# Output projection of the sequence before, moved behind the second gate and up products

## The diff under test

On TensorE the projection of b-1 is issued behind the second gate and up products of b, instead of ahead of them, so it stands next to the key transposes and the scores. On VectorE the second silu of b comes ahead of the residual of b-1. All work, buffers and semaphores stay.

```diff
@@ VectorE, body of b
                 silu(b, 0)
                 gated(b, 0)
+                silu(b, 1)
                 if b > 0:
                     residual(b - 1, ps_o, slice(0, T), b)
-                silu(b, 1)
                 masked(b)
                 gated(b, 1)
@@ TensorE, body of b
                     gate_up(b, 0)
                     if b > 0:
                         down(b - 1, 2, out_parts(b - 1))
-                        project(b - 1, out_parts(b - 1))
                     pe.wait_ge(q_ready, b + 1)
                     pe.wait_ge(k_ready, b + 1)
                     gate_up(b, 1)
+                    if b > 0:
+                        project(b - 1, out_parts(b - 1))
                     for n in range(LB):
                         mm = nc.tensor.transpose(ps_t[:, part(n)], kT[p][:, part(n)], identity[:])
```

## What the kernel has to compute

```python
# x: 8 sequences x 512 tokens x 128 features, float32; decay mask per block of 128 tokens
xn = layernorm(x)                                  # no scale, no shift
v = xn @ Wv * (1 - 0.99)
k = sigmoid(xn @ Wk + bk);  q = sigmoid(xn @ Wq + bq)
a = einsum('bntd,bnsd->bnts', q, k) * decays       # 4 blocks of 128 tokens each
y = a @ v (inside each block) + decayed state of the earlier blocks (sums of k^T v)
attn = y @ Wo
h = silu(xn @ wg.T) * (xn @ wu.T)                  # hidden size 384, weights are integers / 127
ffn = h @ wd.T
out = x + attn + ffn
```

## Where the time went without the edit

| What | Value |
|---|---|
| Median of 3 runs | 104.61 us |
| Lowest and highest run | 102.41 and 105.11 us |
| The profiled execution's own time | 103.79 us |
| Its span in the trace | 102.0 us |
| Mean granted TensorE clock | 0.983 of full speed |
| TensorE busy | 93.1 us (91%) |
| VectorE busy | 68.0 us (67%) |
| GpSimd busy | 57.6 us (56%) |
| ScalarE busy | 54.2 us (53%) |

### Its profile

How to read it: one execution, slowest core, us unless ns; L and a number is a source line. 1 busy time by engine, 2 the same in 40 slices (tenths; PEclk the granted TensorE clock), 3 DMA queues, 4 the chain that set the end, 5 groups by cost and what they waited for, 6 DMA issues and landing times.

```text
span 102.0 us, 1587 instructions
## 1 busy us (share of the span) xinstructions
PE 93.1 (91%) x534; PEld 76.1 (75%) x534; DVE 68.0 (67%) x164; ACT 54.2 (53%) x111; POOL 57.6 (56%) x93
## 2 busy tenths in 40 slices
PE   4862979999999999999999999999999999999970
PEld 4751638987699869986898689868987898778740
DVE  0329789965888497929792979297935793488750
ACT  1513355757376737672777268536754575547300
POOL 3040060549964996499648964896589757605400
PEclk9999759999999999999999999999999999999999
DMA  1982146000062005300440045002200140002003
GB/s 52 247 337 80 53 182 206 0 10 0 0 232 76 0 0 172 146 0 0 161 148 3 0 116 193 6 0 100 106 0 0 50 156 6 0 6 100 0 6 103
DMA packets 4617, 7.79 MB, mean 76 GB/s; under 512 B 512, under 2 KB 1664, under 8 KB 4608
## 3 DMA queue, kind: packets, MB, share of 16 engines
q1 hardware_dynamic: 4176, 6.88, 19.9%
q10 hardware_dynamic: 432, 0.79, 2.3%
HBM read 5.57 MB, written 2.10 MB: 75 GB/s over the span
## 4 chain that ended last, share of the span: by engine, by line
PE 82%; DMA 6%; DVE 4%; issue 3%; ACT 1%; SPq 1%
PE ps_a L486 7%; PE ps_o L469 7%; PE ps_z L498 6%; DMA ffn_int<-in_ffn_w 6%; PE ps_o L448 6%; PE ps_o L451 5%; PE ps_a L495 5%; PE ps_z L513 5%; PE ps_t L430 4%; PE ps_g L448 4%; PE ps_g L451 3%; PE ps_u L448 3%; PE ps_u L451 3%; PE ps_t L483 3%; PE ps_q L435 2%
## 5 line engine op out<-in xcount | busy, mean ns | idle before, releaser
L221 POOL TENSOR_TENSOR h_lo<-h,h_hi 128x512 fp32r<-128x512 f32 x22 | 28.4, 1291 | 15.0 <-ACT h_hi L268 14.9
L268 ACT CAST h_hi<-h 128x512 fp32r<-128x512 f32 x24 | 14.7, 614 | 1.1 <-DVE h L350 1.1
L360 DVE TENSOR_TENSOR z<-ps_z,decay_c 128x512 f32<-128x512 f32 x8 | 5.5, 690 | 13.6 <-PE ps_z L513 13.6
L264 ACT ACTIVATE sig_g<-ps_g 128x512 f32<-128x512 f32 x16 | 9.6, 599 | 7.2 <-PE ps_g L451 7.2
L344 DVE SCALAR_TENSOR_TENSOR silu_g<-ps_g,sig_g 128x512 f32<-128x512 f32 x16 | 11.0, 686 | 3.1 <-ACT sig_g L264 3.1
L264 ACT ACTIVATE sig_g<-ps_q 128x512 f32<-128x512 f32 x8 | 4.8, 598 | 12.4 <-PE ps_q L451 12.4
L448 PE MATMUL ps_o<-h_lo,ffn_hi 128*128 128x512 f32 (+1 forms) x24 | 11.2, 465 | 0.1
L350 DVE SCALAR_TENSOR_TENSOR h<-ps_u,silu_g 128x512 f32<-128x512 f32 x16 | 11.0, 686 | 0.3
L216 POOL TENSOR_SCALAR xn<-xt,minus_mean,rstd 128x128 f32<-128x128 f32 x24 | 10.5, 453 | 1.0 <-issue 1.0
L256 ACT ACTIVATE qT<-ps_q,qk_f 128x512 f32<-128x512 f32 x8 | 5.5, 689 | 9.3 <-PE ps_q L438 9.3
L321 DVE BATCH_NORM_STATS2 stats<-xt 128x6 f32<-128x128 f32 x32 | 7.0, 279 | 4.6 <-DMA xt<-in_x_tok 4.6
(11 more groups left out here) (85 smaller groups left out, 216.6 us busy)
## 6 DMA issues: line engine op xcount, KB each, us to landing
xf<-in_x_feat SPq DMA_DIRECT2D x8, 256.0 KB, 3.0
xt<-in_x_tok SPq DMA_DIRECT2D x7, 256.0 KB, 2.7
out_y<-y_out SPq DMA_DIRECT2D x7, 256.0 KB, 2.0
ffn_int<-in_ffn_w SPq DMA_DIRECT2D x3, 192.0 KB, 6.1
decay_c<-in_decay ACTq DMA_DIRECT2D x1, 512.5 KB, 6.2
xt<-in_x_tok SPq DMA_DIRECT2D x2, 128.0 KB, 3.1
out_y<-y_out SPq DMA_DIRECT2D x2, 128.0 KB, 2.2
qk_f<-in_qk_w ACTq DMA_DIRECT2D x1, 129.0 KB, 2.9
```

Of the source, the lines that this page charges most:

```text
L221: nc.gpsimd.tensor_tensor(h_lo[:, c], h[:, c], h_hi[:, c].bitcast(F32), ALU.subtract).then_inc(h_lo_ready[c], 1)
L264: nc.scalar.activation(sig_g[:, c], gate_bank[c][:], ACT.Sigmoid, scale=SCALE).then_inc(sig_g_ready, 1)
L268: nc.scalar.copy(h_hi[:, c], h[:, c]).then_inc(h_hi_ready, 1)
```

## Measured

Slower: a run takes 1.1% more time than it did.

| | Before | Changed |
|---|---|---|
| Median of 20 runs each | 104.46 us | 104.13 us |
| Mean of the 20 (worked out from the runs) | 104.50 us | 104.47 us |
| Lowest and highest | 102.41, 106.68 us | 103.60, 106.82 us |
| Ratio by the comparison, changed over before | | 1.0114, interval 1.0067 to 1.0161 |
| Span of the profiled execution | 102.0 us | 103.8 us |

The table contradicts itself: the median of all runs fell by 0.3 us, the ratio says 1.1% slower. The ratio compares only runs within 1.5% of the fastest one of their own kernel, which leaves 7 of the 20 runs before (those up to 103.95 us, mean 103.04 us) and 17 of the 20 changed ones (those up to 105.15 us, mean 104.21 us). The 1.011 is the quotient of these two means, and the limits follow from the fastest runs, 102.41 and 103.60 us. So the question is whether the 1.2 us between the fastest runs belongs to the change.

The account below looks back on a forecast made before the run. TensorE was taken to bound the kernel; moving 0.86 us of projection behind the second gate and up products summed to -0.86 + 0.86 = 0 us in each of seven sequences, so no change: 104.4 us, range 102.4 to 105.4 us.

Parts of the forecast that it names:

- the sum is 0: On the path in each of seven sequences: -0.86 + 0.86 = 0 us, projection swapped with second gate and up products.
- TensorE is busy for all 10.49 us: Stage of one sequence: TensorE has work throughout, so it bounds the kernel where the change acts.
- Idle of 0.06 us ahead of the swap, which stays: Down product waits for the low part of h, 0.29 against 0.23 us; removing it would give only 0.4 us, 0.4%.
- The residual would begin near 91.1 and end near 91.8, 0.4 us ahead of the masking: VectorE, last sequence: residual starts near 91.1 instead of 90.20; masking begins at 92.24, leaving about 0.4 us slack.
- The tail is not touched: Behind the last scores: the chain over VectorE and ScalarE stays as it was.
- The strongest way to be slower: Late residual delays masking and second gated product some 0.3 us every sequence, giving 107 us; slower by over 2%: chance 0.05.

## Review

### Why the prediction of no change was right on the mechanism, and why the comparison moved

The prediction said: TensorE is full in each sequence, the change swaps 0.86 us of projection with four products of 0.23 us that stand beside it, the sum is 0 us per sequence, and the kernel takes 104.4 us, no change. It was measured at 104.13 us against 104.46 us (medians of 20), with a ratio of 1.011 (1.0067 to 1.0161) between the faster runs of each. The time came out inside the stated range of 102.4 to 105.4 us.

**The main cause of the outcome: the change moves work within an engine that never waits, so it saves and costs nothing there.** From the key transposes of the second sequence to those of the eighth, TensorE was busy without a gap for 63.05 us before and 63.12 us after; two more traces of the old order (one with 12 more warm-up products in the opening) took 63.10 and 63.07 us, and three more of the new order (one with those products, one with the VectorE half of the change undone) 63.08, 63.07 and 63.12 us. The means of three old and four new ones differ by 0.02 us. When the projection was cut to 8 columns, each sequence became shorter by 0.69 us, all that this took away from TensorE: the projection is on the path, and its place is not what matters.

**The 1.1% of the ratio is not shown to be an effect of the change, and the evidence stands against it.** The 1.8 us between the two profiled spans lie, but for 0.1 us, ahead of the first key transposes (17.25 and 18.94 us), where both kernels issue the same instructions. Of these 1.69 us, 1.36 us are eight products that ran while the TensorE clock stood at half in one execution and not in the other; the other 0.33 us go back to the load of the second sequence's tokens, whose statistics VectorE began at 11.36 us and not at 11.06 us. Over eight traces that start lay between 11.06 and 12.54 us, and the gate products followed it by 4.23 to 4.26 us each time. The clock alone does not explain how the runs scatter either: runs with the same mean clock of 0.983 had spans from 101.0 to 103.2 us. The kernel before, timed against itself, gave a ratio of 1.006 with an interval of 1.0006 to 1.0114; a second sitting of the changed kernel gave 1.0049 with an interval of 0.9968 to 1.0129 and a run of 103.02 us. With runs from 102.4 to 106.8 us, a ratio of the faster runs hangs on where the few fastest happen to lie; four of the 20 before lay below 103 us. Over all 37 and 26 runs the means are 104.46 and 104.43 us with a standard error of 0.25 us of their difference, so that they agree to 0.03 us is luck, and a real effect of a few tenths is not excluded by the times.

The Trainium skill ("TensorE: Matmul & The Clock Gate", Part 1) states that half speed is the default and that activity releases it. The traces agree. The first six warm-up products took 2.93 us and six later ones 1.50 us, in the first trace of either kernel, though the profile's clock column says 1.00 from the start. In the opening the clock fell in or after an idle of TensorE of 1.9 to 3.6 us in seven traces, and it did not in the eighth, where 12 more warm-up products had left an idle of 1.1 us (1.00 up to 18.14 us); with an idle of 1.9 us left by the same filling in another execution, it fell.

**Point by point.** "TensorE is busy for all 10.49 us": right, 10.52 us after. "Idle of 0.06 us ahead of the swap, which stays": right, the down product takes 0.29 us in the chain as before. "The residual would begin near 91.1 and end near 91.8, 0.4 us ahead of the masking": right in kind; it began 0.20 us behind the start of the key transposes, where the prediction comes to 0.3, and 0.53 us were left. "The tail is not touched": right, 8.12 us from the last key transposes to the last VectorE operation in both. The strongest way to be slower, a late residual that holds up the masking by 0.3 us in every sequence, did not come, not even where the projection was moved and the residual left ahead of the silu: 63.12 us for the six sequences, and the masking 1.42 us after the key transposes as ever.

**The step that failed** is the silent one between "the sum is 0" and "no change". The prediction summed the seven steady sequences, put at nothing, without a reason, what the opening of 17 us could add or take, and took the spread of three runs for the range of the time. In its place the runs showed that two executions of the same opening instructions took 17.25 and 18.94 us: 1.69 us, where the sum had 0 and the largest wait that it named was 0.06 us a sequence. A forecast of no change should have said that this kernel's comparison can stray by about 1%. That such a stray is the cause of the measured 1.1% is the likeliest reading and is not proved.

What stays open: none of the first 20 runs of the changed kernel came below 103.6 us and 5 of the 20 of before did. Chance, the placing of the program in memory, or a few tenths of a real effect in the opening were not told apart; the later 103.02 us speaks for chance. Why the token load lands earlier or later was not asked by any experiment.

### What to carry to other kernels

On an engine that shows no idle, moving work earns only what it saves in waits, so first sum the waits at that place; here they were 0.06 us a sequence. When kernels differ by about 1%, cut the traces at a fixed instruction and compare stages: here the steady part repeats within 0.07 us of 63 us, while whole runs scatter by over 4 us. In the stretch where they scatter, look at what waits for the loads before the clock is blamed: here the half clock cost 1.36 us in the one trace of eight in which it reached products that nothing else held up, and nothing that the other traces show. And time the old kernel against itself once before a small ratio is believed.

### What the runs showed of the hardware that was not expected

- Two executions of identical instructions had the TensorE clock at half for 3.4 and for 6.8 us in the opening (over eight traces: not at all in one, 3.4 us in two, 6.8 us in five); a product with 512 columns takes 0.43 us at half and 0.23 us at full clock from start to start.
- Keeping the clock up did not shorten the opening: it was 18.14 us at full clock and 17.25 us with 3.4 us at half, since the load of the second sequence's tokens landed late enough to hold up VectorE (its statistics began at 11.92 us, not 11.06 us). The first gate product followed that start by 4.23 to 4.26 us in all eight traces, at half and at full clock.
- VectorE operations of 0.69 us on 128x512 that stand in a row start 0.61 us apart (91.55, 92.16 and 92.77 us in the kernel with the residual left ahead of the silu), so a row of them is shorter than the sum of their durations.
- The three key transposes took 0.38 us in the chain behind the 8-column stub, and 0.33 us behind a full projection.
